# Second weight quantized from three raw buffers instead of two, its blocks at a seven-step pitch, the last blocks moved into the second product

### What does this kernel compute?

```python
y = einsum('bsd,od->bso', x, weight)
low = einsum('bsd,bdr->bsr', x, lora_A[label])
y = y + einsum('bsr,or->bso', low, lora_B_w) * 0.5

def quantize(v):                       # by rows
    scale = clip(max(abs(v), axis=-1), 1e-8) / 127
    return clip(round(v / scale), -128, 127), scale

w_int, w_scale = quantize(weight2)     # 2048 x 2048
y_int, y_scale = quantize(y)
out = x + (y_int @ w_int.T) * y_scale * w_scale.T
```

### What was edited?

There are three raw buffers for the second weight instead of two; the room comes from halving the scratch that is set aside for software DMA from 16384 to 8192 bytes. A pair of blocks now takes seven steps of the stream instead of six, with the maxima first, then reciprocal and multiply for each block, and one free step. Twelve blocks and the multiply of the thirteenth lie in the stream; what is left of blocks 12 to 15 follows the finishing of output units 2 to 9 on VectorE, and ScalarE converts blocks 13 to 15 after its share of the turned y. The clamp and the division by 127 of the block's scale go from VectorE to GpSimd, behind its reduction.

```diff
--- before.py
+++ after.py
@@ -20,6 +20,7 @@
 EPS = 1e-8
 LORA_SCALING = 16.0 / 32.0
 DMA = 16
+SCRATCH = 8192
 
 
 class Steps:
@@ -67,26 +68,29 @@
     DOWN_AT = 12
 
 
-    pieces = [("top", 0), ("top", 1)]
-    for j in range(0, NB, 2):
-        pieces += [("scale", j), ("mult", j), ("scale", j + 1), ("mult", j + 1)]
-        if j + 2 < NB:
-            pieces += [("top", j + 2), ("top", j + 3)]
+    W2_RAW = 3
+    LATE = 4
+    PAIR_STEPS = 7
     y_tops_from = 3 * PARTS + SPLIT + 1
-    piece_at = {}
-    at = A_AT + 1
-    for piece in pieces:
-        while y_tops_from <= at < y_tops_from + NT:
-            piece_at[at] = ("y_top", at - y_tops_from)
-            at += 1
-        piece_at[at] = piece
-        at += 1
+    piece_at = {y_tops_from + t: ("y_top", t) for t in range(NT)}
+    for j in range(0, NB - LATE, 2):
+        at = A_AT + 1 + j // 2 * PAIR_STEPS
+        piece_at.update({at: ("top", j), at + 1: ("top", j + 1), at + 2: ("inverse", j), at + 3: ("mult", j),
+                         at + 4: ("inverse", j + 1), at + 5: ("mult", j + 1)})
+    at = y_tops_from + NT
+    late = NB - LATE
+    piece_at.update({at: ("top", late), at + 1: ("top", late + 1), at + 2: ("inverse", late), at + 3: ("mult", late)})
     scaled_at = {piece[1]: i for i, piece in piece_at.items() if piece[0] == "mult"}
 
+
+    after_unit = {2: [("inverse", late + 1)], 3: [("mult", late + 1)], 4: [("top", late + 2)], 5: [("top", late + 3)],
+                  6: [("inverse", late + 2)], 7: [("mult", late + 2)], 8: [("inverse", late + 3)],
+                  9: [("mult", late + 3)]}
+
     out_units = [(q, t) for t in range(NT) for q in range(2)] + [(q, t) for q in range(2, NQ) for t in range(NT)]
 
     with ExitStack() as ctx:
-        base = [16512]
+        base = [SCRATCH + 128]
 
         def sb(name, shape, dt, size):
             tensor = nc.alloc_sbuf_tensor_at(name, shape, dt, offset=base[0])
@@ -106,7 +110,7 @@
         quarter_bytes = C * BANK * 2
         w2_at = base[0]
         w2_ints = sb("w2_ints", [P, NQ, C, BANK], BF16, NQ * quarter_bytes)
-        w2_raw = sb("w2_raw", [P, 2, PAIRS, P, 2], F32, 2 * C * P * 4)
+        w2_raw = sb("w2_raw", [P, W2_RAW, PAIRS, P, 2], F32, W2_RAW * C * P * 4)
         w2_scale = sb("w2_scale", [P, D], F32, D * 4)
         ring_at = base[0]
         w_split = sb("w_split", [P, SPLIT, 2, BANK], F32R, SPLIT * 2 * BANK * 4)
@@ -149,7 +153,7 @@
         a_loaded = sem("a_loaded")
         x_loaded = [sem(f"x_loaded{c}") for c in range(C)]
         w_loaded = [sem(f"w_loaded{n}") for n in range(RAW)]
-        w2_loaded = [sem(f"w2_loaded{n}") for n in range(2)]
+        w2_loaded = [sem(f"w2_loaded{n}") for n in range(W2_RAW)]
         x_again_loaded = [sem(f"x_again_loaded{t}") for t in range(NT)]
         x_high_ready = sem("x_high_ready")
         x_low_ready = sem("x_low_ready")
@@ -163,7 +167,7 @@
         low_spread = sem("low_spread")
         low_stack_ready = sem("low_stack_ready")
         w2_part_ready = sem("w2_part_ready")
-        w2_top_ready = sem("w2_top_ready")
+        w2_scale_ready = sem("w2_scale_ready")
         w2_scaled = sem("w2_scaled")
         w2_ready = sem("w2_ready")
         y_done = sem("y_done")
@@ -208,10 +212,10 @@
                 sp.dma_start(x_raw[:, c, :], x_turned[c]).then_inc(x_loaded[c], DMA)
 
             def load_w2(j):
-                if j >= 2:
-                    sp.wait_ge(w2_scaled, j - 1)
-                sp.dma_start(w2_raw[:, j % 2, :, :, :].rearrange("p g n i -> p (g n i)"), w2[j]
-                             ).then_inc(w2_loaded[j % 2], DMA)
+                if j >= W2_RAW:
+                    sp.wait_ge(w2_scaled, j - W2_RAW + 1)
+                sp.dma_start(w2_raw[:, j % W2_RAW, :, :, :].rearrange("p g n i -> p (g n i)"), w2[j]
+                             ).then_inc(w2_loaded[j % W2_RAW], DMA)
 
             load_w(0)
             load_x(0)
@@ -229,8 +233,10 @@
             for i in range(len(x_after) - RAW, STREAM):
                 if i + RAW < STREAM and i + RAW >= len(x_after):
                     load_w(i + RAW)
-                if piece_at.get(i, ("", 0))[0] == "mult" and piece_at[i][1] + 2 < NB:
-                    load_w2(piece_at[i][1] + 2)
+                if i == A_AT + 1:
+                    load_w2(2)
+                if piece_at.get(i, ("", 0))[0] == "mult" and piece_at[i][1] + W2_RAW < NB:
+                    load_w2(piece_at[i][1] + W2_RAW)
             for t in range(NT):
                 sp.wait_ge(y_done, 3 * NT + t + 1)
                 sp.dma_start(x_again[t][:, :], x[t * P:(t + 1) * P, :]).then_inc(x_again_loaded[t], DMA)
@@ -267,8 +273,10 @@
                                          in_offset=bass.IndirectOffsetOnAxis(ap=a_row[:, 0:1], axis=0)).then_inc(a_loaded, DMA)
             for j in range(NB):
                 pool.wait_ge(w2_part_ready, j + 1)
-                nc.gpsimd.partition_all_reduce(w2_scale[:, j * P:(j + 1) * P], w2_part[:, j % 2, :], P,
-                                               bass.bass_isa.ReduceOp.max).then_inc(w2_top_ready, 1)
+                scale = w2_scale[:, j * P:(j + 1) * P]
+                step(nc.gpsimd.partition_all_reduce(scale, w2_part[:, j % 2, :], P, bass.bass_isa.ReduceOp.max))
+                step.settle()
+                nc.gpsimd.tensor_scalar(scale, scale, EPS, 1.0 / Q_MAX, ALU.max, ALU.mult).then_inc(w2_scale_ready, 1)
 
         @block.scalar
         def _(act):
@@ -320,12 +328,9 @@
                     if i == q * PARTS + PARTS - 1 + SPLIT:
                         for t in range(NT):
                             take_y(q, t)
-                for j in range(NB):
+                for j in scaled_at:
                     if scaled_at[j] + 2 == i:
                         w2_round(j)
-            for j in range(NB):
-                if scaled_at[j] + 2 >= STREAM:
-                    w2_round(j)
             early_ints(0)
             early_ints(1)
             take_early(0)
@@ -334,6 +339,8 @@
             early_ints(3)
             take_early(2)
             take_early(3)
+            for j in range(late + 1, NB):
+                w2_round(j)
 
         @block.vector
         def _(dve):
@@ -371,24 +378,23 @@
                 last.then_inc(low_stack_ready, 1)
 
             def w2_top(j):
-                dve.wait_ge(w2_loaded[j % 2], DMA * (j // 2 + 1))
+                dve.wait_ge(w2_loaded[j % W2_RAW], DMA * (j // W2_RAW + 1))
                 if j >= 2:
-                    dve.wait_ge(w2_top_ready, j - 1)
-                v.tensor_reduce(w2_part[:, j % 2, :], w2_raw[:, j % 2, :, :, :].rearrange("p g n i -> p n g i"),
+                    dve.wait_ge(w2_scale_ready, j - 1)
+                v.tensor_reduce(w2_part[:, j % 2, :], w2_raw[:, j % W2_RAW, :, :, :].rearrange("p g n i -> p n g i"),
                                 mybir.AxisListType.XY, ALU.max, apply_absolute_value=True).then_inc(w2_part_ready, 1)
 
-            def w2_scales(j):
-                scale = w2_scale[:, j * P:(j + 1) * P]
-                dve.wait_ge(w2_top_ready, j + 1)
-                step(v.tensor_scalar(scale, scale, EPS, 1.0 / Q_MAX, ALU.max, ALU.mult))
-                step.settle()
-                step(v.reciprocal(w2_inverse[:, :], scale))
+            def w2_inverses(j):
+                dve.wait_ge(w2_scale_ready, j + 1)
+                if j:
+                    dve.wait_ge(w2_scaled, j)
+                step(v.reciprocal(w2_inverse[:, :], w2_scale[:, j * P:(j + 1) * P]))
 
             def w2_mult(j):
                 q, m = divmod(j, PER_Q)
                 step.settle()
                 ints = w2_ints[:, q, :, m * P:(m + 1) * P].bitcast(I16).rearrange("p (g i) n -> p g i n", i=2)
-                v.tensor_tensor(ints, w2_raw[:, j % 2, :, :, :].rearrange("p g n i -> p g i n"),
+                v.tensor_tensor(ints, w2_raw[:, j % W2_RAW, :, :, :].rearrange("p g n i -> p g i n"),
                                 w2_inverse[:, :].unsqueeze(1).unsqueeze(1).to_broadcast([P, PAIRS, 2, P]), ALU.mult
                                 ).then_inc(w2_scaled, 1)
 
@@ -434,7 +440,7 @@
                 v.tensor_tensor(result[n % RESULTS][:, :], result[n % RESULTS][:, :], x_again[t][:, cols], ALU.add
                                 ).then_inc(result_ready, 1)
 
-            does = {"top": w2_top, "scale": w2_scales, "mult": w2_mult, "y_top": y_top}
+            does = {"top": w2_top, "inverse": w2_inverses, "mult": w2_mult, "y_top": y_top}
             for i in range(STREAM):
                 w_low(i)
                 if i < len(x_after):
@@ -446,9 +452,6 @@
                     does[piece_at[i][0]](piece_at[i][1])
                 if i == DOWN_AT + SPLIT + 1:
                     stack_low()
-            for i in sorted(piece_at):
-                if i >= STREAM:
-                    does[piece_at[i][0]](piece_at[i][1])
             y_scales(0)
             late_ints(0)
             y_scales(1)
@@ -465,6 +468,8 @@
             take_late(3)
```

(4 more changed lines are left out.)

### What does the profiler show before the change?

The page is one execution under the profiler, slowest core; times in us unless marked ns, Lnnn a source line. Parts: engine busy times, 40 slices in busy tenths (PEclk is TensorE's granted clock), DMA queues, the critical chain, the costliest instruction groups (busy, mean ns, idle before and its releaser), DMA issues.

```text
span 276.9 us, 2952 instructions; the slowest of 8 cores (271.3 to 276.9 us)
## 1 busy us (share of the span) xinstructions
PE 255.1 (92%) x1132; PEld 184.9 (67%) x1138; DVE 185.5 (67%) x216; ACT 96.2 (35%) x123; POOL 21.5 (8%) x29
## 2 busy tenths in 40 slices
PE   1999999999998896996999958999999999999994
PEld 0788886688886685775887837888888554444441
DVE  1574629495974985967949769899938834444443
ACT  3553531147362261570541734521544510000000
POOL 0320003001101103011011011001000000000000
PEclk9999999999999999799899996999999999999999
DMA  6999954636296294493492771974108922222222
GB/s 156 311 308 315 312 191 119 207 92 228 77 272 185 76 296 159 121 323 127 174 307 89 244 212 76 311 219 116 38 2 252 352 81 78 76 76 76 78 76 76
DMA packets 17518, 47.64 MB, mean 172 GB/s; under 512 B 2080, under 2 KB 2080, under 8 KB 14944
## 3 DMA queue, kind: packets, MB, share of 16 engines
q1 hardware_dynamic: 17424, 47.19, 53.7%
q0 software_dynamic: 80, 0.26, 0.4%
HBM read 43.25 MB, written 4.19 MB: 171 GB/s over the span
## 4 chain that ended last, share of the span: by engine, by line
PE 57%; DVE 23%; DMA 18%; issue 0%; ACT 0%; SPq 0%; ACTq 0%
PE bank L561 20%; DMA w_raw<-w 16%; PE bank L478 10%; PE bank L479 10%; PE bank L480 10%; DVE w_ints L391 9%; DVE w_part L377 5%; DVE w_split L356 4%; DVE w_inverse L385 3%; PE bank L517 3%; DMA x_raw<-x_turned 2%; PE bank L547 1%; DVE w_scale L383 1%; PE bank L487 1%; PE bank L490 1%; PE bank L493 1%
## 5 line engine op out<-in xcount | busy, mean ns | idle before, releaser
L478 PE MATMUL bank<-w_split,x_split 128*128 128x512 f32 x252 | 101.1, 401 | 9.1 <-DVE w_split L356 8.9
L479 PE MATMUL bank<-w_split,x_split 128*128 128x512 f32 x252 | 99.8, 396 | 0.0
L480 PE MATMUL bank<-w_split,x_split 128*128 128x512 f32 x252 | 99.7, 395 | 0.0
L286 ACT ACTIVATE w_split<-w_raw 128x512 fp32r<-128x512 f32 x68 | 42.5, 629 | 79.0 <-PE bank L480 55.3
L478 PEld LDWEIGHTS bank<-w_split,x_split 128*128 128x128 f32 x252 | 48.5, 192 | 22.6 <-DVE w_split L356 11.8
L356 DVE TENSOR_TENSOR w_split<-w_raw,w_split 128x512 fp32r<-128x512 f32 x64 | 43.1, 674 | 26.2 <-ACT w_split L286 26.1
L561 PE MATMUL bank<-w_ints,y_turned 128*128 128x512 bf16 x250 | 55.1, 379 | 0.3
L480 PEld LDWEIGHTS bank<-w_split,x_split 128*128 128x128 f32 x252 | 48.4, 192 | 10.4
L479 PEld LDWEIGHTS bank<-w_split,x_split 128*128 128x128 f32 x252 | 48.6, 193 | 10.0
L377 DVE TENSOR_REDUCE w_part<-w_raw 128x128 f32<-128x2048 f32 x16 | 36.5, 2284 | 24.8 <-DMA w_raw<-w 24.8
L561 PEld LDWEIGHTS bank<-w_ints,y_turned 128*128 128x128 bf16 x256 | 24.9, 98 | 29.5
(11 more groups left out here) (42 smaller groups left out, 75.2 us busy)
## 6 DMA issues: line engine op xcount, KB each, us to landing
w_raw<-w SPq DMA_DIRECT2D x68, 256.0 KB, 5.1
w_raw<-w SPq DMA_DIRECT2D x16, 1024.0 KB, 7.1
x_raw<-x_turned SPq DMA_DIRECT2D x16, 256.0 KB, 8.6
x_again<-x SPq DMA_DIRECT2D x4, 1024.0 KB, 8.0
out<-result SPq DMA_DIRECT2D x16, 256.0 KB, 2.4
labels<-label SPq DMA_DIRECT2D x1, 0.5 KB, 5.5
a_raw<-lora_a,a_row POOLq DMA_INDIRECT x1, 8.3
```

Source lines behind the costliest of these rows:

```text
L286: copy(w_split[:, i % SPLIT, 0, :], w_raw[:, i % RAW, :], ACT.Copy).then_inc(w_high_ready, 1)
L478: mm(bank[:, :], x_split[:, t, 0, c, :], w_split[:, s, 0, :], start=c == 0, stop=False)
L479: mm(bank[:, :], x_split[:, t, 0, c, :], w_split[:, s, 1, :], start=False, stop=False)
L480: return mm(bank[:, :], x_split[:, t, 1, c, :], w_split[:, s, 0, :], start=False, stop=False)
```

### How fast was the old version?

| | |
|---|---|
| time, median of 3 runs | 295.09 us (292.43 to 296.04) |
| span of the profiled execution, slowest core | 276.9 us (cores 271.3 to 276.9); its own time was not recorded |
| granted TensorE clock, mean by core | 0.975 to 0.987 |
| TensorE busy | 255.1 us (92%) |
| VectorE busy | 185.5 us (67%) |
| ScalarE busy | 96.2 us (35%) |
| DMA moved | 47.64 MB, mean 172 GB/s |
| low half of a first-weight tile (L356, VectorE) | x64, 674 ns each; 667 ns from 60 to 205 us |
| maximum of a block (L377, VectorE) | x16, 2284 ns each |
| multiply of a block (L391, VectorE) | x16, 2280 ns each |
| reciprocal of a block (L385, VectorE) | x16, 953 ns each |
| reduction over partitions (L270, GpSimd) | x16, 1102 ns each |
| chain that ended last | TensorE 57%, VectorE 23%, DMA 18% |

### Did it help?

Run time went up by 26.1%.

The changed kernel took 371.53 us (370.99 to 371.74, 4 runs) against 295.24 us for the kernel before: a ratio of 1.2607, 95% interval 1.2565 to 1.2649. It is 26% slower, where 280 us was forecast. The span of the profiled execution is 369.5 us, and its own time 371.34 us.

The account below looks back on a forecast made before the run. The prediction took in-order VectorE, waiting for second-weight transfers and so starving TensorE, to bound the kernel where the change acts. Its sum was 295.1 - 17.4 + 2 = 279.7 us; it predicted 280 us, range 277 to 287.

Parts of the forecast that it names:

- The clamp on GpSimd, counted as nothing in the prediction: Clamp of the second weight's block scale, moved from VectorE to GpSimd: the prediction counted nothing for it.
- 11.1 us of TensorE's idle time: TensorE's waits for low halves while VectorE waits for second-weight transfers: 8.9 us ahead of L478 plus 2.2 us ahead of L477.
- 6.3 us of lower clock: TensorE from 80 to 170 us, granted clock averaging 0.93: 0.07 of 90 us, to be removed almost whole.
- 17.4 us in all: TensorE's idle time and lower clock together, 11.1 + 6.3 us, taken off 295.1 us as the gain.
- the 2 us left for stalls at the ends of the quarters: Allowance of 2 us added to the sum for stalls that stay at the ends of the quarters.
- the late blocks fit behind the stream: Some 14 us of VectorE work moved behind the stream, where it was busy 23.6 of 57 us; counted as nothing.
- The strongest way to slower: Early 1 MB transfers delay first-weight tiles, ScalarE waits, late blocks delay the last quarter: near 302 us; slower overall 0.02.
- The base of the sum: The kernel before's time of 295.1 us, from which the forecast took 17.4 us and to which it added 2 us.

Follow-up runs that it names:

- run 320: Not a run's label: the count of matmuls TensorE ran from 80 to 170 us in the kernel before, against 399 with the clamp back on VectorE.

### Why was the prediction wrong?

**The main cause.** The clamp on GpSimd, counted as nothing in the prediction, costs about 100 us. Moved alone into the kernel before, it took the time from 277.9 to 379.3 us. With it alone put back on VectorE, the rest of the change took 259.7 us where the kernel before takes 277.9 us. The clamp itself runs for 0.69 us. What costs is that GpSimd then alternates between a reduction over the partitions and an ordinary elementwise operation. In the changed kernel each clamp after a reduction started 6.9 to 10.1 us late, and a reduction that was already due after a clamp about 6 us late: 135.9 + 47.0 = 182.9 us of GpSimd's idle time that no instruction, wait or transfer explains. The profile's mark of it is MODIFY_POOL_CONFIG on GpSimd's sequencer, two at each change of kind: 64 after the change, 32 with the reductions and clamps in pairs, and two before.

The Trainium skill, GPSIMD Engine Reference, section 2.1 (Instruction dispatch), says that the first call to a freshly loaded GpSimd kernel pays about 6 us for loading its code, with no instruction in the profile to show it, and measures it from the same MODIFY_POOL_CONFIG. The 5.72 to 6.00 us ahead of reductions in the changed kernel agree with it. Here the price was paid at every change of kind and not once, and the way back to the elementwise operation was dearer, 6.9 to 10.1 us. That code is loaded in these gaps is what the page suggests and is not shown by a run; that the gaps go with the changes of kind is.

**Why it reached the end of the kernel.** The prediction gave no reason for counting nothing; GpSimd was busy 8% of the span and had room for the work. But the clamp stands inside a chain, from maximum to reduction to clamp to reciprocal, and VectorE, which works in order, waits at the reciprocal while the low halves that TensorE needs stand behind it. VectorE waited there 125.9 us. TensorE's ring of four split tiles covers some of each wait. The rest came out in two forms, idle time of TensorE and longer busy time for the same matmuls: 41.8 + 50.8 = 92.6 us in the span of the changed kernel against the first trace of before. With the clamp alone moved, on the chip where the kernel before takes 278 us, it was 82.3 + 16.2 = 98.5 us.

A part of the longer busy time follows from the stalls: after one of 4.83 us TensorE came back at a granted clock of 0.50, its 1.2 GHz level, with 0.43 us between matmuls instead of 0.26. Another part is the clock of 0.81 described below, which the changed kernel had in places without a stall. How the 50.8 us split between them was not taken apart. What the 0.81 costs the changed kernel in time stays open too, as it was not run on the other chip. In its first 60 us it cost little: of the cores of one execution, two had 0.81 there and ended at 369.0 and 369.5 us, six had 1.00 and ended at 364.4 to 369.2 us. With the clamp alone moved the loss was about 100 us on a chip that gave 1.00 from 20 to 40 us, so the loss as a whole does not need the 0.81.

**The rivals.** That the clamp was held up by work of VectorE is refuted by the trace: VectorE was busy 0.00 us in a gap of 8.32 us. That the reduction itself ends later than its record shows is refuted by the run with the clamp back on VectorE, which used the result of a reduction 2.1 us after its end, where the clamp on GpSimd started 9.78 us after it. That each elementwise operation on GpSimd is slow by itself is refuted by a run with the same 16 reductions and 16 clamps in pairs: two clamps ran back to back behind one gap, eight gaps and 60.1 us instead of sixteen and 135.9 us, and the kernel took 300.8 us. That the seven-step pitch, the third buffer or the late blocks cost time is refuted by the run that kept all three and had the clamp on VectorE: it was 6.7% faster than the kernel before.

**What was right.** The prediction counted 11.1 us of TensorE's idle time and 6.3 us of lower clock, 17.4 us in all, as what the second weight's transfers cost. With the clamp back on VectorE the time fell by 277.9 - 259.7 = 18.2 us, TensorE ran 399 matmuls from 80 to 170 us where it had run 320, and its granted clock there was 1.00 instead of 0.93. The two parts of the term hold as well: against the second trace of the kernel before, TensorE's idle time fell from 21.3 to 9.7 us, by 11.6 us, and its busy time from 256.2 to 248.4 us, by 7.8 us. So this term had the right size, and the 2 us left for stalls at the ends of the quarters were not needed. It was also right that the late blocks fit behind the stream: that run's chain is 96% TensorE. Among the parts the credit goes to the third buffer. With it alone added to the kernel before, the six cores that had the full clock took 257.0 to 257.6 us, against 256.9 to 258.1 us with the pitch and the late blocks as well and 271 to 277 us before.

**The step that failed** is the term of nothing for the clamp on GpSimd, which measured 101.4 us in the kernel before. It was costed by the work of the instruction, and not by what has to happen on GpSimd between a reduction and another kind of instruction. The strongest way to slower that was named, small weight tiles held back behind the early 1 MB transfers, played no part: in the run with the clamp back on VectorE, ScalarE waited 15.8 us for first-weight tiles and TensorE not at all for the low halves made from them, and the time was 259.7 us.

**The base of the sum** was off as well, with no effect on the direction. The 17.4 us came from a trace with a span of 276.9 us and were taken off a time of 295 us. A second trace of the kernel before has a span of 277.5 us and a time of 279.3 us, and in each of the seven profiled executions whose own time is known the two differ by less than 2 us. So 276.9 and 295 did not belong together.

### What carries over to other kernels?

Before moving a small operation to an idle GpSimd, look at what stands beside it: a reduction over partitions next to an elementwise operation cost 6 to 10 us at each change of kind here, with 0.7 to 1.1 us of work in each. Keep one kind on GpSimd in a steady state, or batch by kind; on the chip where the kernel before takes 278 us, alternating in it took 379 us, the changed kernel with pairs 301 us and with the clamp on VectorE, at 0.29 us each, 260 us. In a profile, idle time of GpSimd put down to "issue", with MODIFY_POOL_CONFIG counted in step with the operations, is the sign. Busy shares did not warn of it: GpSimd was busy 8% of the span before and after.

### What did the runs show of the hardware?

A granted clock of 0.81 appears beside 1.00 and 0.50, and it is not bought by idle time. In one execution of the kernel with the third buffer alone, cores 4 and 5 ran at 0.81 from 80 to 170 us with TensorE busy throughout, 344 matmuls on core 4 in the 90 us where core 2 did 398, and ended 21 us later than the six others. By these counts matmuls followed each other at 262 ns instead of 226 ns. In the changed kernel 0.81 came before any stall as well: from 20 to 40 us core 4 ran 78 matmuls at 0.81 and core 0 ran 90 at 1.00. A mean granted clock under 1.00 can thus be time at 0.81, and not only at the lower of two levels, as the section on the profile before has it. The Trainium skill, TensorE: Matmul & The Clock Gate, in its note on the peak-current limiter in Part 1, describes a level of 13/16, that is 0.81, that a limiter puts on a whole die under dense matmuls. The level agrees with these rows; in this execution it held two cores of a die while the other two had 1.00. What decides when it comes was not tried.

GpSimd's 64 MODIFY_POOL_CONFIG are themselves short, 98 ns at most; the 6 to 10 us lie behind them, with no record of what is done.
